# The row sum of the second layer norm, taken by the residual adds instead of by a pass of its own

## The edit

The two residual adds after the Wo projection become fused operations that also accumulate the sum of their 512 results into a column each. A small addition makes the row sum from the two columns. The separate pass over 1024 columns that took this sum for the second layer norm is gone; the sum of squares stays on ScalarE. The first layer norm is as it was.

```diff
             def evac_half(half, bank):
                 pj, pjres = bank
-                s.add("vector", lambda e, ...: e.tensor_tensor(
+                acc = s1a if half == 0 else s1b
+                s.add("vector", lambda e, ...: e.scalar_tensor_tensor(
                     out=x2sb[:, half * 512:(half + 1) * 512], in0=pj[:],
-                    in1=x_sb[:, half * 512:(half + 1) * 512], op=ALU.add),
-                    reads=[pjres, xres], writes=[x2res], tag=f"res1_{c}_h{half}")
+                    scalar=1.0, in1=x_sb[:, half * 512:(half + 1) * 512],
+                    op0=ALU.mult, op1=ALU.add, accum_out=acc[:]),
+                    reads=[pjres, xres], writes=[x2res, f"s1ab{half}"],
+                    tag=f"res1_{c}_h{half}")
             emit_proj("wo", wo, "YT", YT, f"wo{c}", evac_half)
-            emit_ln_sums(c, x2res, x2sb, 2)
+            s.add("vector", lambda e: e.tensor_copy(fenceV[:], s1a[:]),
+                  reads=["s1ab0", "s1ab1"], writes=["s1ab0", "s1ab1"],
+                  tag=f"res1f_{c}", cost=80)
+            st2 = stats[2]
+            s.add("vector", lambda e, st2=st2: e.tensor_tensor(
+                out=st2["s1"][:], in0=s1a[:], in1=s1b[:], op=ALU.add),
+                reads=["s1ab0", "s1ab1"], writes=["st2_s1"],
+                tag=f"res1s_{c}", cost=80)
+            s.add("scalar", lambda e, x2sb=x2sb, st2=st2: e.activation(
+                junkS[2][:], x2sb[:], AF.Square, accum_out=st2["s2"][:]),
+                reads=[x2res], writes=["junkS2", "st2_s2"], tag="ln2_sq")
+            s.add("scalar", lambda e, st2=st2: e.copy(fenceS[:], st2["s2"][:]),
+                reads=["st2_s2"], writes=["st2_s2"], tag="ln2_sqf", cost=200)
```

More of the change, by code:

```diff
@@ L285, in build_program @@
         epsc = ec(nc.sbuf_tensor("epsc", [128, 1], F32))
+        s1a = ec(nc.sbuf_tensor("s1a", [128, 1], F32))
+        s1b = ec(nc.sbuf_tensor("s1b", [128, 1], F32))
         fenceV = ec(nc.sbuf_tensor("fenceV", [128, 1], F32))
@@ L651, in evac_half @@
                 pj, pjres = bank
-                s.add("vector", lambda e, half=half, pj=pj, x2sb=x2sb, x_sb=x_sb: e.tensor_tensor(
+                acc = s1a if half == 0 else s1b
+                s.add("vector", lambda e, half=half, pj=pj, x2sb=x2sb, x_sb=x_sb, acc=acc: e.scalar_tensor_tensor(
                     out=x2sb[:, half * 512:(half + 1) * 512], in0=pj[:],
-                    in1=x_sb[:, half * 512:(half + 1) * 512], op=ALU.add),
-                    reads=[pjres, xres], writes=[x2res], tag=f"res1_{c}_h{half}")
+                    scalar=1.0, in1=x_sb[:, half * 512:(half + 1) * 512],
+                    op0=ALU.mult, op1=ALU.add, accum_out=acc[:]),
+                    reads=[pjres, xres], writes=[x2res, f"s1ab{half}"],
+                    tag=f"res1_{c}_h{half}")
             emit_proj("wo", wo, "YT", YT, f"wo{c}", evac_half)
             tap("x2", c, x2res, x2sb[:])
-            emit_ln_sums(c, x2res, x2sb, 2)
+            s.add("vector", lambda e: e.tensor_copy(fenceV[:], s1a[:]),
[11 more added lines that the diff above has]
+                reads=["st2_s2"], writes=["st2_s2"], tag="ln2_sqf", cost=200)
         def back_ffn(c):
```

## The program it belongs to

```python
x = x + attn(layernorm(x))       # causal linear attention, 16 heads of 64
x = x + layernorm(x) @ sign(weight).T

def _layernorm(x, axis=-1, eps=1e-5):
    m = jnp.mean(x, axis=axis, keepdims=True)
    v = jnp.var(x, axis=axis, keepdims=True)
    return (x - m) / jnp.sqrt(v + eps)
```

## Baseline

| | |
|---|---|
| time, median of 2 runs | 1290.87 us (1290.67 to 1291.06) |
| the profiled execution's own time | 1291.88 us |
| its span (slowest core, number 4) | 1290.0 us |
| spans of the 8 cores | 1286.1 to 1290.0 us |
| mean granted TensorE clock | 0.835 to 0.848 of full speed |
| TensorE matmul busy | 1007.2 us (78%) |
| VectorE busy | 681.1 us (53%) |
| ScalarE busy | 486.8 us (38%) |
| GpSimd busy | 160.2 us (12%) |
| chain that ended last | PE 39%, DVE 24%, issue 17%, ACT 10%, DMA 6% |

### Its profile

The page is one execution under the profiler, slowest core; times in us unless marked ns, Lnnn a source line. Parts: engine busy times, 40 slices in busy tenths (PEclk is TensorE's granted clock), DMA queues, the critical chain, the costliest instruction groups (busy, mean ns, idle before and its releaser), DMA issues.

```text
span 1290.0 us, 33312 instructions; the slowest of 8 cores (1286.1 to 1290.0 us)
## 1 busy us (share of the span) xinstructions
PE 1007.2 (78%) x13571; PEld 888.4 (69%) x13571; DVE 681.1 (53%) x1445; ACT 486.8 (38%) x831; POOL 160.2 (12%) x139
## 2 busy tenths in 40 slices
PE   2448888887888888787878778888877888887885
PEld 1436777776677776677767668777766777776785
DVE  3226555456655545665554565554566555456652
ACT  2234433334444333444333344433344443334331
POOL 1201111001111100111110011110011111001110
PEclk9659988888998878898888888888889988888775
DMA  9861100100110000100000011010001000100000
GB/s 167 133 95 34 34 19 34 35 18 34 35 34 18 35 27 25 34 34 23 29 34 24 28 34 35 18 34 34 18 35 34 34 18 34 34 18 34 18 19 17
DMA packets 15142, 46.76 MB, mean 36 GB/s; under 512 B 1424, under 2 KB 1424, under 8 KB 14992
## 3 DMA queue, kind: packets, MB, share of 16 engines
q1 hardware_dynamic: 9504, 33.62, 7.5%
q0 software_dynamic: 5488, 11.01, 5.6%
HBM read 38.86 MB, written 16.78 MB: 43 GB/s over the span
## 4 chain that ended last, share of the span: by engine, by line
PE 39%; DVE 24%; issue 17%; ACT 10%; DMA 6%; POOL 2%; DVEq 1%; POOLq 0%; ACTq 0%
PE att L449 6%; PE pjC L449 6%; PE pjA L449 5%; PE pjB L449 5%; DVE junkV L373 4%; DVE x L652 3%; DMA wk<-wkT 3%; PE ptr L417 3%; ACT YT L643 3%; ACT qT L435 2%; ACT qT L433 2%; DMA wf<-wfT 2%; ACT kev L462 2%; DVE outb L668 2%; DVE kT L438 2%
## 5 line engine op out<-in xcount | busy, mean ns | idle before, releaser
L478 POOL TENSOR_TENSOR rA<-qev,tabS_s 128x512 bf16<-128x512 bf16 x32 | 37.0, 1157 | 943.6 <-ACT qev L462 900.6
L417 PE MATMUL ptr<-ident_s,ln 128*128 128x128 bf16 x512 | 53.3, 267 | 72.2 <-ACT YT L643 52.3
L449 PE MATMUL att<-wo,YT 128*128 128x128 bf16 x544 | 106.1, 259 | 1.2 <-ACT YT L643 1.2
L449 PE MATMUL pjA<-wo,YT 128*128 128x128 bf16 x544 | 106.2, 259 | 0.0
L417 PEld LDWEIGHTS ptr<-ident_s,ln 128*128 128x128 bf16 x512 | 40.7, 119 | 82.2 <-issue 82.0
L643 ACT COPY YT<-ptr 128x1024 bf16<-128x1024 bf16 x32 | 32.4, 1012 | 165.4 <-PE ptr L636 165.4
L449 PE MATMUL att<-wq,ln1T 128*128 128x128 bf16 x512 | 84.0, 231 | 13.3 <-DMA wq<-wqT 13.3
L449 PE MATMUL pjB<-wo,YT 128*128 128x128 bf16 x480 | 94.0, 257 | 0.0
L449 PE MATMUL pjC<-wo,YT 128*128 128x128 bf16 x480 | 94.0, 257 | 0.0
L449 PE MATMUL pjA<-wq,ln1T 128*128 128x128 bf16 x512 | 82.3, 228 | 0.0
L449 PE MATMUL att<-wv,ln1T 128*128 128x128 bf16 x512 | 66.5, 226 | 19.8 <-ACT kev L462 13.5
(11 more groups left out here) (149 smaller groups left out, 3128.9 us busy)
## 6 DMA issues: line engine op xcount, KB each, us to landing
xs<-x SPq DMA_DIRECT2D x32, 512.0 KB, 4.4
out<-outb SPq DMA_DIRECT2D x32, 512.0 KB, 2.8
wq<-wqT POOLq DMA_DIRECT2D x1, 2048.0 KB, 22.7
wk<-wkT POOLq DMA_DIRECT2D x1, 2048.0 KB, 34.3
wv<-wvT POOLq DMA_DIRECT2D x1, 2048.0 KB, 46.3
wo<-woT POOLq DMA_DIRECT2D x1, 2048.0 KB, 18.2
wf<-wfT POOLq DMA_DIRECT2D x1, 2048.0 KB, 25.7
tabS_s<-tabS POOLq DMA_DIRECT2D x1, 256.0 KB, 26.2
```

The lines of the kernel that those rows point to most:

```text
L417: s.add("tensor", lambda e, i=i: e.transpose(ptr[:, i * 128:(i + 1) * 128], src_sb[:, i * 128:(i + 1) * 128], ident[:]), reads=[src_res, " ...
L449: s.add("tensor", lambda e, o=o, i=i, pj=pj, off=off, lsb=lsb, w_sb=w_sb: e.matmul(pj[:, off:off + 128], lsb[:, i * 128:(i + 1) * 128], w_ ...
L478: s.add("gpsimd", lambda e: e.tensor_tensor(out=rAv, in0=HI, in1=Sb, op=ALU.mult), reads=[src_res, "tabS"], writes=["rA"], tag=f"{tag}_rA")
```

## Measured

The edit hardly moved the run time (-0.45%).

| | before | changed |
|---|---|---|
| time, median | 1290.91 us (10 runs) | 1285.19 us (11 runs) |
| ratio | | 0.9955, interval 0.9945 to 0.9964 |
| spans of the 8 cores, profiled execution | 1286.1 to 1290.0 us | 1278.0 to 1286.6 us |
| mean granted clock | 0.835 to 0.848 | 0.841 to 0.853 |
| VectorE busy, slowest core | 681.1 us | 652.3 us |

The medians and ranges here hold all runs of a kernel, the ratios and intervals only those outside a second, slower state of the chip in which the cores of a die show a lower granted clock (1302.35 and 1308.56 us among the 11 of the changed kernel). The change brings 5.7 us, 0.45%: clear of the noise, but a little over a quarter of the 20 us forecast.

A forecast was written before the change was run, and what follows sets the result against it. VectorE was taken to set the pace after the residual adds, TensorE alone the part before. About 0.9 us a chunk over 32 chunks is 29 us, less 9 for clock: 20 us, giving 1271 us, range 1248 to 1295.

The forecast's parts named there:

- The fused add costs no more than the plain one, and its accumulator read 0.08 us: Two residual adds: they keep their width and an assumed 0.69 us; two accumulator reads at 0.08 us each are added.
- The single-column addition is priced like the variance step at 0.15 us: VectorE after the residual adds: one added single-column addition, priced like the small variance step at 0.15 us.
- Removing the row sum takes 0.99 us off VectorE in each chunk: VectorE, per chunk: 1.22 + 0.08 removed, 0.16 and 0.15 added, net 0.99 us less.
- The variance step starts 0.92 us sooner, at the end of ScalarE's square: Path to second normalisation: ScalarE's square becomes the wait; variance step near 709.15 instead of 710.07, 0.92 us sooner.
- The rest of the chunk moves up by as much: After the variance step: VectorE fills the gap with ready rotary products; the stretch moves up about 0.9 us, 29 us over 32 chunks.
- A third comes back because denser work is granted less clock: TensorE alone sets 694 to 704 us, clock 0.69; denser work may be granted less, so 9 of 29 us is taken off.

## Looking back

### Why the prediction was wrong

It forecast 1271 us from a saving of 0.92 us in each of 32 chunks, with a third given back by TensorE's clock. Measured were 1285.19 us, 5.7 us under the 1290.91 us before, or 0.20 us in the mean chunk (37.82 us before, 37.62 after, over all cores).

**The main cause.** Two things hold the gain down, and either of them alone is enough to keep it under 0.3 us a chunk: a small addition on VectorE that waits for GpSimd, and TensorE's clock, which falls to half speed once in nearly every chunk and takes back what VectorE saves beyond that. "Held" below means that filling matmuls on TensorE, whose results nobody reads, kept its clock at full speed in most chunks. Gains in us a chunk:

| | clock free, mean of all chunks | clock held, chunks without a fall |
|---|---|---|
| the change as it is, addition 0.79 us | 37.82 - 37.62 = 0.20 | 37.28 - 37.03 = 0.25 |
| the addition with its second operand as a per-row scalar, 0.21 us | 37.82 - 37.55 = 0.27 | 37.28 - 36.65 = 0.63 |

In the changed kernel as it stands the larger loss is the addition of the two columns of sums: 0.38 us a chunk with the clock held. But repairing it in the real kernel brought only 1285.2 to 1283.5 us, because of the 0.63 us that it is then worth the free clock leaves 0.27. Another 0.29 us of the 0.92 forecast is missing even with both out of the way (0.92 against 0.63): the path behind the sum gives less than was assumed. The split is an estimate, since the held kernels carry extra matmuls and a mean is set against the commonest length. That the free clock keeps the chunk near one length is seen without it: four kernels whose first attention mask starts 19.10, 18.79, 18.66 and 18.28 us after the residual add have mean chunks of 37.82, 37.55, 37.62 and 37.55 us.

**Step by step.**

- *The fused add costs no more than the plain one, and its accumulator read 0.08 us.* Right: 0.69 and 0.08 us.
- *The single-column addition is priced like the variance step at 0.15 us.* This is the step that failed first, a price taken from an operation that did not run under the same conditions. It measured 0.79 us (25.3 us over 32 chunks), 0.16 us in the one chunk without GpSimd work, and 0.21 us in the scalar form beside a running GpSimd product. The earlier profile had a hint: the first rotary product of k on VectorE, with two streamed bf16 inputs of 512 columns, took 1282 ns in the mean beside GpSimd, while the same product of q took 443 ns with GpSimd idle. The Trainium skill, "SBUF — State Buffer", section "Who interferes with whom", says that a VectorE instruction with two SBUF inputs contends with a GpSimd instruction that reads SBUF, and that one with at most one does not, outside the two-port modes. The trace agrees: the addition ends 0.01 to 0.02 us behind GpSimd in 31 of 32 chunks, and the fused add, whose first input is in PSUM, keeps its 0.69 us in the 60 of 64 cases in which a GpSimd product runs beside it.
- *Removing the row sum takes 0.99 us off VectorE in each chunk.* Busy time fell by only 28.8 us (681.1 to 652.3), 0.90 us a chunk, and part of that is a rotary product of k that now waits less for GpSimd (1282 ns to 854 on core 4). At the elu minimum of q VectorE was 0.50 us ahead; with the scalar form it was 0.89 us ahead, near the 0.9 us forecast, though the first rotary product of q then took 639 ns instead of 445 beside GpSimd. The sum was right except for the one price.
- *The variance step starts 0.92 us sooner, at the end of ScalarE's square.* It started 0.10 us sooner: 4.07 us after the first add became 3.97. The new fixed order puts three rotary operations between the row sum's small steps and it, where it had two, and all of them now stand behind the slow addition. ScalarE was not the wait: its last step of the sum of squares was done at 704.15, 0.87 us before the variance step at 705.02. The 1 us between the same two in the kernel before (709.08 to 710.07) was VectorE's own fixed order as well, not idle time. These two products stood in it there:

```profile
709.40 0.41 DVE L482 TENSOR_TENSOR rC<-qev,tabC_s 128x512 bf16<-128x512 bf16 x1
709.73 0.42 DVE L484 TENSOR_TENSOR rD<-qev,tabC_s 128x512 bf16<-128x512 bf16 x1
```

  The order as such cost little: with the old order back the kernel took 1283.0 us against 1285.2, and with the clock held its chunk was 0.07 us shorter.
- *The rest of the chunk moves up by as much.* Too simple. Phi of q came 0.04 us sooner, the first attention mask 0.44 us, the last attention division 0.29 us. Even with the repaired addition and a held clock, 0.91 us at the mask become 0.63 at the chunk's end, all of the loss between the mask and the last division.
- *A third comes back because denser work is granted less clock.* The right suspect with the wrong mechanism and, once the addition is repaired, the wrong size: over half of 0.63 us. In the changed kernel the mean clock was not lower (0.841 to 0.853 against 0.835 to 0.848); with the scalar addition it was (0.826 to 0.831). What matters is where the fall to half speed lies. In the median chunk of core 4 the work up to the last attention division is 0.29 us earlier, the fall begins 0.19 us later (21.79 against 21.60 us after the residual add), and the stretch from that division to the next add grows from 11.40 to 11.62 us. That returns 0.22 of the 0.29 us; that the later fall is what lengthens the stretch is argued from these times, and fits the held kernels, in which the stretch is 9.71 us in all four.

The kernel before already shows the hold in its own chunks. On core 4 one chunk (first add at 743.55) takes 39.80 us, with a fall of 13.64 us and a short one of 3.41 us ahead of it, and the next has a short one too. In the six chunks behind it the fall begins 22.69, 22.28, 22.00, 21.84, 21.72 and 21.66 us after the first add, and they take 37.95, 37.82, 37.72, 37.66, 37.62 and 37.59 us. A late fall makes a long chunk, which makes the next fall come earlier against the work, until the length is back near 37.55 us, which is also the distance from fall to fall. A chunk made shorter by VectorE meets the same correction from the other side. In the typical chunk the change gains 0.10 us (37.62 to 37.52, medians over all cores); the other half of its 0.20 us is that long chunks have become rarer (17 of 240 over 39 us before, 5 after, in the one profiled execution of each). Before, the same two chunks of each core are over 39 us on all eight; what starts them is not known.

The Trainium skill, "TensorE: Matmul & The Clock Gate", Part 1, says that the chip judges TensorE's activity in a free-running window, which does not reset when a kernel starts. The traces fit that, though they cannot show what drives the falls. In the kernel before, the changed one and the one in the old order the distance from fall to fall is 37.55 us in 26 of 34, 28 of 32 and 28 of 33 cases on core 4, while the work moves against it. With the scalar addition it is 34.13, 37.55 and 40.96 us ten times each, and the mean chunk is again 37.55. The length of the fall stays 10.24 us in most chunks (13.64 or 13.66 us in 18 of 31 with the scalar addition).

What stays open: where the 0.29 us between the forecast and the repaired, held kernel are lost between mask and division, why falls come at this distance, and whether a filling that holds the clock in every chunk, on every core, would be faster than the kernel before. The four kernels with this filling were not (1305.3 us at best).

### What to carry to other kernels

Before pricing a saving on one engine, look at the granted clock of the stretch behind it at its levels (here 1.00 and 0.50), not at its mean, and at the distance from one fall to the next: where TensorE falls to half speed once per iteration, an iteration can settle to that distance (here 37.55 us), and work taken off another engine shows up as a later fall instead of as time (here 0.63 us a chunk became 0.27). Price a tiny VectorE operation by its form and by what GpSimd does beside it, not by its width: beside a GpSimd product, two streamed SBUF operands of one column cost 0.79 us, the same sum with a per-row scalar 0.21.

### What the runs showed of the hardware that had not been expected

- A VectorE addition of 128x1 elements was stretched to 0.79 us (1.08 at most) by a GpSimd product of 1.16 us that it shared no data with; a VectorE pass with an accumulator over one fp32 tensor (1.21 us) and a copy of one column (0.15 us) beside the same products were not.
- TensorE's fall to half clock could be moved by 4 us or removed by some 20 filling matmuls of 512 columns, at the price of longer attention: with them the stretch from the last division to the next residual add took 9.7 us instead of 11.4, but that division itself came 1.4 us later (27.58 against 26.19). Misplaced, the filling cost 5.2%.
- With the filling and the scalar addition, 3 to 12 of 30 chunks of a core had a fall of about 13.66 us and took over 41 us, which spread the spans of one program from 1272.9 to 1310.7 us.
- With the filling in the changed kernel, cores 0 to 3 spent 533 to 567 us of their spans at a granted clock of 0.81, and cores 4 to 7 none; a chunk there took at least 37.2 us instead of 37.03. Without the filling only cores 4 and 5 of the kernel before showed this level, for 55 us of their last 93; their spans are the longest of the eight.
